# Time mixing folded into the projection weights of an RWKV-style attention, and the scan of the exponentials moved ahead of the values

**Profile.** The page is one execution under the profiler, slowest core; times in us unless marked ns, Lnnn a source line. Parts: engine busy times, 40 slices in busy tenths (PEclk is TensorE's granted clock), DMA queues, the critical chain, the costliest instruction groups (busy, mean ns, idle before and its releaser), DMA issues. The chain is left out here.

```text
span 3996.0 us, 89258 instructions
## 1 busy us (share of the span) xinstructions
PE 2953.4 (74%) x35522; PEld 2030.4 (51%) x35522; DVE 2448.1 (61%) x6802; ACT 1529.1 (38%) x3093; POOL 773.2 (19%) x823
## 2 busy tenths in 40 slices
PE   4667888886557788888654777988856487798884
PEld 3434565654444456565443445656534344465653
DVE  6675665557667557545756755654575775565457
ACT  4144444422414444442241544444324154344432
POOL 4122212101213221210121322121112132212110
PEclk7578999997657899889765889988966588898896
DMA  1011000000001100000000110000000011000000
GB/s 39 6 39 31 15 3 3 15 20 1 7 6 42 31 12 3 2 18 16 1 7 6 42 34 9 3 2 18 17 1 8 6 43 34 9 3 2 22 13 6
DMA packets 65269, 59.75 MB, mean 15 GB/s; under 512 B 16403, under 2 KB 54212, under 8 KB 64838
## 3 DMA queue, kind: packets, MB, share of 16 engines
q1 hardware_dynamic: 63606, 53.24, 4.9%
q10 hardware_dynamic: 1232, 0.61, 0.1%
HBM read 36.29 MB, written 2.10 MB: 10 GB/s over the span
## 5 line engine op out<-in xcount | busy, mean ns | idle before, releaser
L1254 POOL TENSOR_TENSOR l1t_ss<-l1t_ss,neghalf 128x16 f32<-128x16 f32 x64 | 243.1, 3798 | 461.0 <-DVE l1t_ss L1288 461.0
L167 POOL TENSOR_TENSOR ln_y_rstd<-ln_var_eps,neghalf 128x4 f32<-128x4 f32 x64 | 64.8, 1013 | 1092.3 <-DVE ln_var_eps L188 1056.5
L1464 PE MATMUL l1t_ring<-l1f_qkv,x_normT 128*128 128x512 f32 x384 | 232.2, 738 | 18.7 <-ACT x_normT L1159 10.5
L2179 ACT ACTIVATE l2r_P<-l2r_bank_score 128x512 f32<-128x512 f32 x320 | 173.7, 594 | 178.1 <-PE l2r_bank_score L1901 178.1
L2179 ACT ACTIVATE l2a_P<-l2a_bank_score 128x512 f32<-128x512 f32 x320 | 173.7, 594 | 172.4 <-PE l2a_bank_score L1901 172.4
L2071 DVE CUSTOM_DVE_ANT_0 l2r_masked<-l2r_bank_ring,l2r_neg_wide 128x512 bf16<-128x512 f32 (+1 forms) x256 | 148.7, 622 | 76.7 <-PE l2r_bank_ring L1870 76.4
L2071 DVE CUSTOM_DVE_ANT_0 l2a_masked<-l2a_bank_ring,l2a_neg_wide 128x512 bf16<-128x512 f32 (+1 forms) x256 | 148.9, 622 | 71.3 <-PE l2a_bank_ring L1870 70.0
L1870 PE MATMUL l2r_bank_ring<-l2r_k_head,l2r_q_head 32*128 32x128 f32 x2432 | 174.4, 284 | 19.9 <-DVE l2r_m L2071 9.9
L1901 PE MATMUL l2r_bank_score<-l2r_q_head,l2r_k_head 32*128 32x128 f32 x2560 | 186.7, 283 | 2.6 <-DMA l2r_q_head<-l2r_shiftT 1.2
L1901 PE MATMUL l2a_bank_score<-l2a_q_head,l2a_k_head 32*128 32x128 f32 x2560 | 186.0, 282 | 3.0 <-DMA l2a_q_head<-l2a_shiftT 1.6
L1870 PE MATMUL l2a_bank_ring<-l2a_k_head,l2a_q_head 32*128 32x128 f32 x2432 | 174.5, 284 | 16.7 <-DVE l2a_m L2071 7.1
(11 more groups left out here) (619 smaller groups left out, 7751.1 us busy)
## 6 DMA issues: line engine op xcount, KB each, us to landing
l1t_v_low<-l1t_v SPq DMA_DIRECT2D x112, 130.0 KB, 2.4
l2e_w<-in_L_ffn_w SPq DMA_DIRECT2D x96, 128.0 KB, 2.2
l1f_qkv<-in_L_ffn_wqkv SPq DMA_DIRECT2D x8, 768.0 KB, 4.4
l1f_tables<-in_l_tables SPq DMA_DIRECT2D x8, 512.0 KB, 5.9
l1f_w<-in_L_ffn_w SPq DMA_DIRECT2D x8, 341.0 KB
x_in<-in_L_attn_hidden_states SPq DMA_DIRECT2D x10, 256.0 KB, 3.5
l1f_wo<-in_L_ffn_wo SPq DMA_DIRECT2D x8, 256.0 KB, 4.7
l2a_q_head<-l2a_shiftT SPq DMA_DIRECT2D x128, 2.0 KB
```

The lines of the kernel that those rows point to most:

```text
L167: pool.tensor_tensor((b.yrs if post else b.rs)[:, p, :], b.ve[:, p, :], b.neghalf[:, 0:NT], ALU.pow).then_inc(s["post_rstd"] if post else ...
L1254: pool.tensor_tensor(ss[:, n % 2], ss[:, n % 2], b.neghalf[:, 0:2 * H8], ALU.pow).then_inc(s["rn_ready"], 1)
L1464: pe.matmul(take(what, n)[:, :], hT[:, p, j * 128:(j + 1) * 128], lw.qkv[:, c * INNER:(c + 1) * INNER], start=True, stop=True)\
L2179: act.activation(self.P[:, use % self.P_RING].rearrange("k h q -> k (h q)"), self.score_bank(h, g)[:, :], ACT.Exp, scale=self.scale).then_ ...
```

**Timings so far.**

| what | value |
|---|---|
| time, median of 3 | 3988.82 us (3984.69 to 3989.2) |
| the profiled execution | 3997.76 us, span 3996.0 us |
| DVE / PE / ACT / POOL busy share | 61% / 74% / 38% / 19% |
| mean granted TensorE clock | 0.827 |
| block of the second attention, second pass, first DVE instruction to first of the next block | 1174.31 to 1211.65 us |
| transposes of the two sequences in it, PE | 1177.85 and 1179.16 us, 1.12 us each |
| copy of the first transposed sequence, ACT | 1179.41 us, 0.58 us |
| mixed input of r, second sequence, DVE (the last one) | 1184.80 us, 0.75 us |
| exponential of k, first sequence, ACT | 1183.67 us, 0.60 us |
| exponential of r, first sequence, ACT | 1186.19 us, 0.60 us |
| second sequence's first product `ek * v` on DVE | 1195.34 us |
| last product by Wo's start on PE, second sequence | 1205.36 us |
| DVE in the launch block on a 128x128 fp32 tile | 0.23 us by a scalar, 0.29 us with two tensors |
| first DVE instruction of the first pass | 29.27 us |

**Reference program.**

```python
last_x = concatenate([zeros, x[:, :-1, :]], axis=1)
k = (x * mix_k + last_x * (1 - mix_k)) @ Wk.T        # v and r likewise
sr = sigmoid(r)
ew = exp(-exp(time_decay))
# per token t, from alpha = beta = 0:
euk   = exp(u + k_t)
wkv_t = (alpha + euk * v_t) / (beta + euk)
alpha = ew * alpha + exp(k_t) * v_t
beta  = ew * beta  + exp(k_t)
out = (wkv * sr) @ Wo.T
```

**Patch.** The weights are prepared once in the launch block: `now_k = mix_k * Wk` (by row, as the contraction runs over partitions) and `Wk = Wk - now_k`; likewise for v and r. In the block itself the DVE instructions that make `dx` and the three mixed inputs go. PE instead makes two products into the same bank for each of k, v and r: the new weights by the stream, then the remaining weights by the stream read one column earlier, twelve for a pair instead of six. The DVE scan of `beta`, which reads the exponential of k alone, stands ahead of the wait for v; the denominator gets a buffer of its own and is formed right behind the scan of `alpha`; one of the waits on DVE's own writes goes.

```diff
+    for c in "kvr":
+        w["now_" + c] = ctx.enter_context(nc.sbuf_tensor("l1a_now_" + c, [D, D], F32))
...
-        dx = sb("dx", [128, PAIR, S])
-        mixed = {c: sb("x" + c, [128, PAIR, S]) for c in "kvr"}
+        den = sb("den", [128, PAIR, S])
...
-            for p in range(PAIR):
-                last_x = b.xT_pad[:, p, 3:3 + S]
-                dve.wait_ge(s["xT_ready"], p + 1)
-                step(dve.tensor_tensor(dx[:, p, :], b.xT[:, p, :], last_x, ALU.subtract))
-                step.settle()
-                for c, mix, ready in (("k", w["mk"], s["xk_ready"]), ("v", w["mv"], s["xv_ready"]), ("r", w["mr"], s["xr_ready"])):
-                    dve.scalar_tensor_tensor(mixed[c][:, p, :], dx[:, p, :], mix[:, 0:1], last_x,
-                                             ALU.mult, ALU.add).then_inc(ready, 1)
             ew = w["ew"][:, 0:1].to_broadcast([128, S])
             for p in range(PAIR):
                 dve.wait_ge(s["exp_k_ready"], p + 1)
+                step(dve.tensor_tensor_scan(beta[:, p, 1:], ew, ek[:, p, :], 0.0, ALU.mult, ALU.add))
                 dve.wait_ge(s["v_ready"], p + 1)
                 step(dve.tensor_tensor(ekv[:, p, :], ek[:, p, :], v_ps[p][:, :], ALU.mult))
-                step(dve.tensor_tensor_scan(beta[:, p, 1:], ew, ek[:, p, :], 0.0, ALU.mult, ALU.add))
                 step.settle()
                 step(dve.tensor_tensor_scan(alpha[:, p, 1:], ew, ekv[:, p, :], 0.0, ALU.mult, ALU.add))
+                dve.wait_ge(s["exp_uk_ready"], p + 1)
+                step(dve.tensor_tensor(den[:, p, :], euk[:, p, :], beta[:, p, 0:S], ALU.add))
                 step.settle()
-                dve.wait_ge(s["exp_uk_ready"], p + 1)
 
                 step(dve.tensor_tensor(ekv[:, p, :], euk[:, p, :], v_ps[p][:, :], ALU.mult))
-                step.settle()
-                step(dve.tensor_tensor(euk[:, p, :], euk[:, p, :], beta[:, p, 0:S], ALU.add))
+                dve.wait_ge(s["exp_r_ready"], p + 1)
+                step(dve.scalar_tensor_tensor(er[:, p, :], er[:, p, :], 1.0, den[:, p, :], ALU.add, ALU.mult))
                 step.settle()
                 step(dve.tensor_tensor(ekv[:, p, :], ekv[:, p, :], alpha[:, p, 0:S], ALU.add))
-                dve.wait_ge(s["exp_r_ready"], p + 1)
-                step(dve.scalar_tensor_tensor(er[:, p, :], er[:, p, :], 1.0, euk[:, p, :], ALU.add, ALU.mult))
-                step.settle()
                 step(dve.reciprocal(er[:, p, :], er[:, p, :]))
...
-                for c, wc, ps, got, ready in (("k", w["wk"], k_ps, s["xk_ready"], s["k_ready"]),
-                                              ("v", w["wv"], v_ps, s["xv_ready"], s["v_ready"]),
-                                              ("r", w["wr"], r_ps, s["xr_ready"], s["r_ready"])):
-                    pe.wait_ge(got, p + 1)
-                    pe.matmul(ps[p][:, :], wc[:], mixed[c][:, p, :], start=True, stop=True).then_inc(ready, 1)
+                pe.wait_ge(s["xT_ready"], p + 1)
+                for c, ps, ready in (("k", k_ps, s["k_ready"]), ("v", v_ps, s["v_ready"]), ("r", r_ps, s["r_ready"])):
+                    pe.matmul(ps[p][:, :], w["now_" + c][:], b.xT[:, p, :], start=True, stop=False)
+                    pe.matmul(ps[p][:, :], w["w" + c][:], b.xT_pad[:, p, 3:3 + S], start=False, stop=True).then_inc(ready, 1)
...
+            for c in "kvr":
+                step(dve.tensor_scalar(l1a["now_" + c][:], l1a["w" + c][:], l1a["m" + c][:, 0:1], None, ALU.mult))
+            step.settle()
+            for c in "kvr":
+                step(dve.tensor_tensor(l1a["w" + c][:], l1a["w" + c][:], l1a["now_" + c][:], ALU.subtract))
```

More of the change, by code:

```diff
@@ L957, in l1_attn @@
         k_ps, v_ps, r_ps, y = bank("k"), bank("v"), bank("r"), bank("y")
-        s = b.sems.take("l1a", LN_SEMS + "xk_ready xv_ready xr_ready k_ready v_ready r_ready "
+        s = b.sems.take("l1a", LN_SEMS + "k_ready v_ready r_ready "
                  "exp_k_ready exp_uk_ready exp_r_ready rwkv_ready")
```

**After the run.** Change in run time: -0.22%.

The kernel after takes 3979.06 us, the median of 20 runs (3966.48 to 3986.53), against 3987.3 us before (20 runs, 3974.75 to 3996.58). The ratio is 0.9978 with a 95% interval of 0.997 to 0.9987, which is 8.8 us less (5.2 to 12). The forecast was 3983.6 us and 5.2 us less, counted from the 3988.82 us of the first three runs.

The account below looks back on a forecast made before the run. DVE was taken to set the block's end. A pass gains 1.1 to 2.2 us, 1.65 in the middle, four passes 6.6; less 1.4 at the launch, net 5.2 us less: 3983.6 us, 3976.5 to 3989 eight times in ten.

Parts of the forecast that it names:

- That DVE sets the end of the block: In this block DVE works almost without a gap for 25 us, while PE and ACT run beside it.
- That most of the 5.4 us of mixing comes back as a wait for PE: First sequence: removing 5.44 us of mixes mostly leaves DVE waiting; `ek * v` starts at 1184.8 to 1186.0 instead of 1185.46.
- That the products start at the low clock and the clock rises after one or two of them: PE's products for k and v: pitch 1.71 us at the low clock, 0.86 us once it rises after one or two.
- The scan out of the first chain: First sequence's DVE chain: the scan runs while v is awaited, so 1.2 us of it leaves the chain.
- The shorter chain: DVE, each sequence: about two fewer waits on its own writes, 0.11 us each, and better overlap give 0.2 us.
- The earlier start: First sequence on DVE: `ek * v` starts at about 1184.8 to 1186.0 instead of 1185.46, taken at about 0.05 us a pass.
- The launch work: Launch block: six 128x128 instructions behind the last load add about 1.4 us, once.
- That nothing moves outside this block: Rest of the kernel, apart from this block and the launch: the sum put it at no change.
- The way to the other side: Twelve products at low clock, v at about 1187.2, later block's clock lowered: about 3993 us; slower by over 0.2% had 0.07.

**Why the prediction was right in direction and too small in size.**

**The main cause.** The block became shorter because DVE's chain in it starts and ends earlier, and the larger part of that comes from the scan of the exponentials, which now runs in a wait that the fold opened. Before, the block took 37.34 us in each of four passes, after it 35.17 to 36.18, together 7.4 us less; the added weight preparation at the launch took 1.3 us back. With the folded products and DVE's old order the blocks took 1.0 us more than before, with the new order and the old products 2.3 us less, and with both 7.4 us less. With the single wait for v moved ahead of the scan, all instructions being the same, they took 3.95 us more again. The moment at which PE's clock rises differs by up to 1 us between passes with the same products. With this taken out, by an estimate from the starts of the second product with v, the scan in the wait is worth 4.7 us in both comparisons, the shorter chain of DVE 2.3, and the fold by itself 0.4.

**That DVE sets the end of the block: right.** In the kernel before, six added products that nothing waits for left the block at 37.34 us and only raised its granted clock from 0.59 to 0.68; two scans of 1.22 us on DVE, put behind the quotients, made it 1.4 us longer; they took 2.25 us, and the 0.74 us that DVE had waited for PE there went.

**That most of the 5.4 us of mixing comes back as a wait for PE: right.** In the kernel after DVE idles 4.74 to 5.38 us ahead of its first scan. The first product with v starts 10.69 to 11.67 us into the block, where it started at 11.15 us: three passes gain 0.29 to 0.46 us and the fourth loses 0.52. The forecast gave 0.66 us earlier to 0.54 us later.

**That the products start at the low clock and the clock rises after one or two of them: right in three of the four passes, and it can be priced.** PE idles 7.77 us ahead of the transposes. The granted clock is 0.52 in the stretch of transposes and k's products in the second pass, 0.50 in the fourth, and 1.00 in the 7 to 9 us behind it, which are the levels of 1.2 and 2.4 GHz:

```profile
1170.30:1175.10 4.80, 4.56 (x12) 2.40 (x13) 0.68 (x3) 2.34 (x5) 0.59 (x1) 0.52 0.19 56
1175.10:1184.30 9.20, 9.16 (x22) 3.76 (x20) 7.86 (x8) 2.95 (x6) 0.00 (x0) 1.00 0.00 0
3151.30:3158.10 6.80, 6.51 (x14) 3.14 (x15) 0.78 (x5) 3.09 (x8) 0.64 (x1) 0.50 0.12 36
3158.10:3165.00 6.90, 6.90 (x18) 3.05 (x17) 6.54 (x8) 2.26 (x4) 0.00 (x0) 1.00 0.00 0
```

(A stretch of the timeline, its length, the busy time of PE, its weight loads, DVE, ACT and POOL, then the granted clock, the DMA share and GB/s.) In the fourth pass the clock rose in the third product, and that block is the one of 36.18 us. With extra products that kept PE active ahead of the transposes, k's two products took 0.96 and 0.87 us instead of 1.84 and 1.11, and the four blocks fell by another 5.5 us. The Trainium skill, TensorE: Matmul & The Clock Gate, section "What's actually happening", says of the clock that "the default state is throttled, and activity releases the throttle"; this trace agrees, with 0.50 behind the idle time and 1.00 once PE had worked through the first products.

**The terms of the sum.** The scan out of the first chain was forecast at 1.2 us and is 1.14. The shorter chain was forecast at 0.2 us for each sequence and is 0.28 (9.60 instead of 9.88 us); this term was sized too small, by 0.6 us over eight sequences. The new chain waits for DVE's own writes four times where the old one did six times; that two such waits went, and not one as the description of the change has it, is what the forecast had reckoned with, at 0.11 us each. The earlier start was taken at about 0.05 us a pass and came to 0.15 on average. So a pass gained 1.85 us and not 1.65. The launch work was forecast at 1.4 us and cost 1.32. Together the sum gives 6.1 us less where 5.2 was forecast.

**That nothing moves outside this block: not shown, and the failed step if there is one.** The sum put the rest of the kernel at no change. The measured time is 8.8 us less (5.2 to 12), within the range of the forecast, but the fall of 0.22% lies beyond the 0.2% that it gave a chance of 0.71 not to be passed. The 6.1 us of the block and the launch lie inside the interval; the 2.7 us beyond them have no cause shown, so that the time fell within the range doesn't show that the sum was complete. The folded products with DVE's old order are a plainer warning: two comparisons on different chips gave a time 0.24% and 0.20% below the kernel before (0.11% and 0.15% by the medians), although the blocks and the launch were 2.1 to 2.3 us longer in both profiles. The kernel after with its wait for v moved, with k's products at the high clock, and with half of the products, also came out lower than blocks and launch give, by 3 to 6 us, which alone would be within their intervals. PE's added work alone, with unchanged blocks, gave 0.09% less (0.22% less to 0.04% more). The new order alone, with the old products, gave 2.0 us less for blocks that were 2.3 us shorter.

The mean granted clock of the runs goes the same way. It was 0.829 for the kernel before, 0.829 with the new order alone and 0.828 with DVE's chain made longer, but 0.835 in the kernel after, with the folded products and DVE's old order, and with PE's added work alone. By an estimate, the rise within the block, from 0.59 to 0.69 in the kernel after over 150 of 3980 us, makes about 0.004 of these 0.006. More activity of PE that helps other blocks, or blocks that begin at another point because their predecessor's length now depends on the rise of the clock, would both fit. Which of them it is, or chance, stays open.

**The way to the other side** had all twelve products at the low clock and 3993 us. It didn't come near: in the kernel after the clock had risen by the end of the third product even in the slowest of the four passes. It also had more activity of PE lowering the clock of what follows; no run shows that, and with six added products the mean granted clock was higher, 0.835 against 0.829.

**What to carry to other kernels.**

Work taken off the engine that sets the end is worth only what the next wait leaves of it: here 5.44 us of DVE work a pass became about 5 us of idle time, and the block gained only once independent work, the scan, was put into that idle time. So look for the operand that comes last, and put what needs only the earlier ones ahead of its wait. When an engine's work moves to PE behind a long idle time, price its products at the low clock, and judge a small change by the length of its own block as well as by the time, for the blocks around it can vary by more than the change.

**What the runs showed of the hardware that was not expected.**

Blocks that no change touches come in a few distinct lengths within one execution. In the kernel after, the second of the two attention parts in the sublayer that follows this one runs from 363.20 to 467.18 us in the first pass, which is 103.98 us, and from 1346.58 to 1453.77 in the second, 107.19 us, with the same instructions:

```profile
363.20 0.06 DVE L1249 MEMSET x_normT<- 64x2 f32 x1 [0.60 <-PEq L1587]
...
467.18 0.06 DVE L1623 MEMSET l1m_hT<- 64x2 f32 x1 [0.61 <-PEq L1158]
...
1346.58 0.06 DVE L1249 MEMSET x_normT<- 64x2 f32 x1 [0.60 <-PEq L1587]
...
1453.77 0.06 DVE L1623 MEMSET l1m_hT<- 64x2 f32 x1 [0.61 <-PEq L1158]
```

In the profile of the kernel before the same block took 107.13 to 107.35 us in all four passes, and with nothing changed but two more scans on DVE it took 103.99, 105.36, 104.00 and 104.03. Two executions of one kernel (the folded products with DVE's old order) gave 108.14, 108.14, 108.17 and 105.32 us, and 108.22, 108.21, 107.34 and 104.02. So a single profile can't show what a change did to these blocks. A block set by DVE alone repeated to 0.01 us (37.34, 37.34, 37.34, 37.33 us). Once the fold made it wait for products at a clock that rises at varying moments, it spread over 1.0 us. Over the 20 runs of the kernel after the time fell as the mean granted clock rose, 3966.48 us at 0.838 and 3986.53 us at 0.832.

A wait of DVE for its own last instruction has a price: two independent instructions of 0.69 us start 0.61 us apart, and with the wait between them 0.72 or 0.73. These rows are of the kernel before, second pass, with a wait behind the first two and none behind the third:

```profile
1188.57 0.69 DVE L998 TENSOR_TENSOR l1a_exp_k_v<-l1a_exp_uk,l1a_v 128x512 f32<-128x512 f32 x1
1189.29 0.69 DVE L1000 TENSOR_TENSOR l1a_exp_uk<-l1a_exp_uk,l1a_beta 128x512 f32<-128x512 f32 x1
1190.02 0.69 DVE L1002 TENSOR_TENSOR l1a_exp_k_v<-l1a_exp_k_v,l1a_alpha 128x512 f32<-128x512 f32 x1
1190.63 0.68 DVE L1004 SCALAR_TENSOR_TENSOR l1a_exp_r<-l1a_exp_r,l1a_exp_uk 128x512 f32<-128x512 f32 x1
```

The Trainium skill, VectorE: DVE Perf Modes, section "The DRAIN you can't avoid", says: "A next op that is not held starts earlier". The trace agrees: 0.61 us behind the start of one that takes 0.69. By the same section a chain of eight copies takes as long with a semaphore after each as with one after the last alone. Here a wait on DVE's own semaphore costs 0.11 to 0.12 us, and the measurement decides: with the same nine operations in a sequence's chain, another order with four such waits in place of six shortened it from 9.88 to 9.60 us.
